# Two-layer max message passing on a graph: a ring of four 12-column parts, and two columns of 48 fetched by TensorE

**Profile.** How to read it: one execution, slowest core, us unless ns; L and a number is a source line. 1 busy time by engine, 2 the same in 40 slices (tenths; PEclk the granted TensorE clock), 3 DMA queues, 4 the chain that set the end, 5 groups by cost and what they waited for, 6 DMA issues and landing times.

```text
span 10826.8 us, 171173 instructions
## 1 busy us (share of the span) xinstructions
PE 4382.5 (40%) x33427; PEld 3313.4 (31%) x33427; DVE 5348.1 (49%) x11325; ACT 2060.8 (19%) x3131; POOL 6856.5 (63%) x6728
## 2 busy tenths in 40 slices
PE   4999999996322222222222223322222222222220
PEld 4999999994211111111111112111111111111110
DVE  7999999993433333333333333333333333333333
ACT  5777777773200000000000000000000000000000
POOL 3333333330477777777777777777777777777776
PEclk9999999997656666666666565566666656666665
DMA  1000000001233333333333332333333333333332
GB/s 38 12 12 13 12 12 12 13 13 38 70 98 91 94 92 92 94 91 99 92 94 94 91 99 78 85 94 91 98 87 98 92 94 94 91 99 93 93 94 79
DMA packets 385907, 792.42 MB, mean 73 GB/s; under 512 B 191418, under 2 KB 208768, under 8 KB 352208
## 3 DMA queue, kind: packets, MB, share of 16 engines
q0 software_dynamic: 214208, 332.02, 14.7%
q10 hardware_dynamic: 54368, 310.44, 7.7%
q1 hardware_dynamic: 117290, 149.49, 4.6%
HBM read 464.95 MB, written 327.92 MB: 73 GB/s over the span
## 4 chain that ended last, share of the span: by engine, by line
PE 24%; POOL 21%; ACTq 20%; issue 15%; DVE 10%; DMA 7%; ACT 1%; DVEq 1%; SPq 0%; POOLq 0%
POOL lower L603 21%; ACTq L438 15%; PE psum L861 14%; PE psum L852 7%; DVE lower L1206 6%; ACTq L434 5%; DMA states<-lower 4%; DMA lower<-table,idx 2%; DVE lower L1198 2%; PE psum L822 1%; PE psum L816 1%; POOL lower L612 1%; DMA lower<-states,lidx 0%; PE psum L911 0%; DMA arena<-in_dst 0%
## 5 line engine op out<-in xcount | busy, mean ns | idle before, releaser
L603 POOL DMA_INDIRECT lower<-table,idx x6120 | 5781.5, 945 | 2231.7 <-issue 1881.3
L939 PE MATMUL psum<-We,lower 128*128 128x384 f32 x3124 | 1624.4, 691 | 4102.7 <-DVE lower L1198 4090.5
L1198 DVE TENSOR_TENSOR lower<-lower,psum 128x384 f32<-128x384 f32 x1564 | 748.7, 547 | 4724.1 <-DMA lower<-table,idx 4724.0
L939 PEld LDWEIGHTS psum<-We,lower 128*128 128x128 f32 x3124 | 848.1, 282 | 4854.2 <-DVE lower L1198 4230.1
L1206 DVE SCALAR_TENSOR_TENSOR lower<-lower,mask 128x96 f32<-128x96 f32 x5988 | 1922.5, 321 | 211.0
L592 POOL DMA_INDIRECT sums_dram<-total,sidx x123 | 301.2, 2449 | 1460.6 <-ACT total L694 1446.3
L1127 DVE TENSOR_TENSOR lower<-ramp_p,p_of 128x4096 bf16<-128x4096 bf16 x492 | 1126.0, 2289 | 64.9 <-PE psum L852 44.2
L852 PE MATMUL psum<-lower 128*128 128x100 bf16 x15744 | 1051.7, 208 | 11.7 <-DVE lower L1127 8.9
L852 PEld LDWEIGHTS psum<-lower 128*128 128x128 bf16 x15744 | 936.5, 98 | 84.3 <-issue 5.5
L861 PE MATMUL psum<-arena 125*128 125x289 bf16 x6200 | 941.3, 288 | 0.0
L702 ACT ACTIVATE mask<-same 128x24 f32 (+1 forms) x262 | 44.3, 216 | 4671.6 <-DVE carry L1210 4615.2
(11 more groups left out here) (194 smaller groups left out, 2348.3 us busy)
## 6 DMA issues: line engine op xcount, KB each, us to landing
states<-lower ACTq DMA_DIRECT2D x260, 1152.0 KB, 4.6
lower<-table SPq DMA_DIRECT2D x8320, 0.4 KB
lower<-table ACTq DMA_DIRECT2D x8320, 0.4 KB
lower<-in_ea_main SPq DMA_DIRECT2D x260, 384.0 KB, 5.7
lower<-table,idx POOLq DMA_INDIRECT x6120
XA<-in_x SPq DMA_DIRECT2D x10, 840.0 KB
table<-arena SPq DMA_DIRECT2D x12, 672.0 KB
nodebc<-nodes_dram SPq DMA_DIRECT2D x123, 64.0 KB, 3.1
```

The source lines that it names most:

```text
L603: pool.indirect_dma_start(out=gbuf[b][:, n, :], out_offset=None, in_=table[:, :], in_offset=bass.IndirectOffsetOnAxis(ap=idx[b][:, n:n + 1 ...
L939: nc.tensor.matmul(bank[q][:, 0:4 * D], ea_q[b][:, q, :], We[k][:, :], start=True, stop=True).then_inc(s_q[k], 1)
L1198: tt(rows, rows, bank[q][:, 0:n * D], ALU.add).then_inc(s_qadd[k], 1)
```

**Old kernel.**

| what | value |
|---|---|
| median of the timed runs | 10836.73 us |
| profiled execution | 10828.5 us (span 10826.8 us) |
| GpSimd (POOL) busy | 6856.5 us, 63% |
| VectorE (DVE) busy | 5348.1 us, 49% |
| TensorE (PE) busy | 4382.5 us, 40% |
| ScalarE (ACT) busy | 2060.8 us, 19% |
| window of 4000 to 5000 us (first max pass) | POOL 751.59 us in 796 instructions, DVE 363.21, PE 229.08, granted clock 0.60, DMA share 0.34 |
| first and last indirect fetch of the max passes | 2806.1 and 10666.3 us |

**Task.**

```
def _egnn_conv(x, src, dst, edge_attr, W_msg, W_edge, W_root, b):
    msg = x[src] @ W_msg + edge_attr @ W_edge
    agg = segment_max(msg, dst, num_segments=x.shape[0])
    agg = where(isneginf(agg), 0.0, agg)
    return agg + x @ W_root + b
h = maximum(_layernorm(x), 0);  x = x + mean_layer(h)
h = maximum(_layernorm(x), 0)
x = x + leaky_relu(_egnn_conv(leaky_relu(_egnn_conv(h, W1...)), W2...))
```

**Modification.** A part is 12 columns and there are four buffers. Of each round of 48 columns, the last column of part 3 is still fetched row by row, but its DMAs are issued in three lots, between the stores. In all rounds but the first of a pass, the last column of parts 0 and 2 is no longer fetched by GpSimd: the message table, kept on chip as three bf16 pieces (`hi_part`, and the middle and low piece in `ml_parts`), is multiplied by one-hots. VectorE makes the one-hots in five pieces of 125 x 640 for each such column (node number divided by 4 against a ramp), TensorE does 25 x 3 products of 384 columns into one bank, and VectorE picks one of four nodes. `own_term` leaves the rounds; the root term is computed with the messages. `split_messages` makes the three pieces ahead of each pass.

```diff
-U = 24
-CLOOPS = EP // (2 * U)
+U = 12
+PARTS = 4
+CLOOPS = EP // (PARTS * U)
+ROWB = PARTS - 1
+ROWH = (3, 3, 2)
+PESET = (0, 2)
+PM = 4
+PG = TILES // PM
+TB = 5
+NB = PG // TB
...
+        POOLU = [U - HWC[b] - PEC[b] for b in range(PARTS)]
...
+        def pe_columns(i, b):
+
+            return 0 if isinstance(i, int) and not 0 < i < CLOOPS else PEC[b]
+        def ahead(i, b):
+
+            return (i, b + 2) if b + 2 < PARTS else (i + 1, b + 2 - PARTS)
...
@@ gpsimd, gather
-                for n in range(min(u, POOLU[b])):
+                for n in range(pool_columns(i, b, u)):
...
@@ scalar, states_pass
+            def split_messages(k):
+                act.wait_ge(s_pe[k], GROUPS + 2)
...
+                        nc.scalar.copy(hi_part[:, at, :], R[:, at, :]).then_inc(s_hi, 1)
...
+                        nc.scalar.copy(ml_parts[:, at, 1, :], sq[n % 2]).then_inc(s_low, 1)
...
-                    fetch_rows(act, mybir.EngineType.Activation, P // 2, s_rowA)
-                    for b in range(2):
-                        store_states(k, i * 2 + b, b, U, i * (2 * U) + b * U)
-                pairs(act, pair, lambda g: own_term(k, g))
+                    for b in range(PARTS):
+                        if b < ROWB:
+                            fetch_rows(act, mybir.EngineType.Activation, P // 2, s_rowA,
+                                       range(sum(ROWH[0:b]), sum(ROWH[0:b + 1])))
+                        store_states(k, i * PARTS + b, b, U, i * (PARTS * U) + b * U)
...
@@ tensor
+            def gather_columns(k, i, b):
+
+                if pe_columns(i, b):
+                    at = columns_before(k, i, b)
+                    e = column_of(b) % 2
+                    to = acc[e][:, 0:PM * D]
+                    pe.wait_ge(s_low, LB * (k + 1))
+                    for j in range(NB):
+                        pe.wait_ge(s_poh, at * NB + (j + 1))
+                        for r in range(TB):
+                            g = j * TB + r
+                            rows = slice(g * PM, (g + 1) * PM)
+                            for m, of in enumerate((hi_part[:, rows, :], ml_parts[:, rows, 0, :], ml_parts[:, rows, 1, :])):
+                                last = nc.tensor.matmul(to, one_hot[e][j][:, r, :], of, start=g == 0 and m == 0,
+                                                        stop=g == PG - 1 and m == 2)
+                    last.then_inc(s_pmm, 1)
...
+                def products(c, i, b, u, col):
+                    edge_products(k, c, i, b, u)
+                    gather_columns(k, *ahead(i, b))
+                chunks(pe, products)
...
@@ vector
+            def one_hots_of(k, i, b):
...
+                    ts(four_u[:, :], srcbc[e][:, :], -1.5, MAGIC4, ALU.add, ALU.add).then_inc(s_ptile, 1)
...
+                    ts(four_b[:, :], four_u[:, :], tile_base[:, 0:1], 1.0, ALU.add, ALU.add).then_inc(s_ptile, 1)
...
+                    for j in range(NB):
+                        tt(one_hot[e][j].rearrange("p g (h e) -> p g h e", e=2),
+                           ramp_p[0:NP, j * TB * PM * 2:(j + 1) * TB * PM * 2]
+                           .rearrange("p (g m e) -> p g m e", m=PM, e=2)[:, :, 0:1, :].to_broadcast([NP, TB, P // 2, 2]),
+                           four_b[:, :].rearrange("p (h e) -> p h e", e=2).unsqueeze(1)
+                           .to_broadcast([NP, TB, P // 2, 2]), ALU.is_equal).then_inc(s_poh, 1)
+
             def chain(k, c, i, b, u, col):
...
+                if pe_columns(i, b):
+                    at = columns_before(k, i, b)
+                    dve.wait_ge(s_pmm, at + 1)
+                    tt(picked[:, :, :], acc[column_of(b) % 2][:, 0:PM * D].rearrange("p (m d) -> p m d", m=PM),
+                       pick[:, bass.ds(i * PCOLS + column_of(b), 1), :].rearrange("p a m -> p (a m)").unsqueeze(2)
+                       .to_broadcast([P, PM, D]), ALU.mult).then_inc(s_pput, 1)
+                    dve.wait_ge(s_pput, at * 3 + 1)
+                    tt(picked[:, 0:2, :], picked[:, 0:2, :], picked[:, 2:4, :], ALU.add).then_inc(s_pput, 1)
+                    dve.wait_ge(s_pput, at * 3 + 2)
+                    dve.wait_ge(s_wrote[b], CHUNKS16[b] * (k - 1) + i * 16)
+                    tt(gbuf[b][:, POOLU[b], :], picked[:, 0, :], picked[:, 1, :], ALU.add).then_inc(s_pput, 1)
+                    dve.wait_ge(s_pput, at * 3 + 3)
+                one_hots_of(k, *ahead(i, b))
+                dve.wait_ge(s_gath[b], gathered_before(k, i, b) + 16 * pool_columns(i, b, u))
...
             def copy_messages(g, s, i):
                 dve.wait_ge(s_pm[1], g + 3)
+                copy(group_of(OWN, g), narrow(6 + s % 2))
                 copy(group_of(R, g), narrow(4 + s % 2)).then_inc(s_pe[1], 1)
...
@@ vector, max_pass
+                split_messages(k)
```

More of the change, by code:

```diff
@@ L110, in gnn_kernel, with spare @@
         dst_i = arena[:, HSW + FJ * CHUNK:HSW + FJ * CHUNK + EP].bitcast(I32)
-        assert FJ * CHUNK + EP <= AW and HSW + AW <= GROUPS * GCOLS + TILES * SW
+        hi_part = arena[0:NP, HI0:MSG_END].bitcast(BF16).rearrange("p (t d) -> p t d", t=TILES)
+        ml_parts = arena[0:NP, ML0:HI0].bitcast(BF16).rearrange("p (t m d) -> p t m d", t=TILES, m=2)
+        taken = [HSW + AW]
+        def spare(words):
+            taken[0] += words
+            assert taken[0] <= MSG_END
+            return arena[:, taken[0] - words:taken[0]]
+        assert FJ * CHUNK + EP <= AW
         same = sb("same", [P, EP])
@@ L117, in gnn_kernel @@
         lower = sb("lower", [P, 2 * OPW + 2 * OTW])
-        gbuf = [lower[:, b * GW:(b + 1) * GW].rearrange("p (u d) -> p u d", u=U) for b in range(2)]
+        gbuf = [lower[:, b * GW:(b + 1) * GW].rearrange("p (u d) -> p u d", u=U) for b in range(PARTS)]
         ohp = [lower[:, b * OPW:(b + 1) * OPW].bitcast(BF16).rearrange("p (k w v) -> p k w v", k=VS // 2, w=P)
@@ L128, in gnn_kernel @@
         featB = [lower[0:D, 1024 + k * 512:1024 + k * 512 + GCOLS] for k in range(2)]
-        assert 2 * OPW + 2 * OTW >= 2 * GW + 2 * EW and FJ * P == 2 * OTW
-        idx = [sb(f"idx{b}", [P, U], I32) for b in range(2)]
-        mask = [sb(f"mask{b}", [P, U]) for b in range(2)]
+        assert 2 * OPW + 2 * OTW >= PARTS * (GW + EW) and FJ * P == 2 * OTW
+        idx = [sb(f"idx{b}", [P, U], I32) for b in range(PARTS)]
+        mask = [sb(f"mask{b}", [P, U]) for b in range(PARTS)]
         rowidx = sb("rowidx", [1, P], I32)
-        ea = [lower[:, 2 * GW + b * EW:2 * GW + (b + 1) * EW] for b in range(2)]
+        ea = [lower[:, PARTS * GW + b * EW:PARTS * GW + (b + 1) * EW] for b in range(PARTS)]
+        slots = lower[:, GW:PARTS * GW].rearrange("p (u d) -> p u d", d=D)
         ea_q = [e.rearrange("p (q c) -> p q c", q=QG) for e in ea]
@@ L137, in gnn_kernel @@
         work = sb("work", [P, 2 * LT * D])
+        stat_words = sb("stat_words", [P, max(TILES * 6, CLOOPS * len(PESET) * PM)])
         nodeA = [work[0:NP, k * GT * D:(k + 1) * GT * D].rearrange("p (t d) -> p t d", t=GT) for k in range(2)]
@@ L140, in gnn_kernel @@
         sq = [work[0:NP, k * LT * D:(k + 1) * LT * D].rearrange("p (t d) -> p t d", t=LT) for k in range(2)]
-        sdg = [sb(f"sdg{k}", [P, 2, CHUNK], I32) for k in range(2)]
-        sdf = [sb(f"sdf{k}", [P, 2, CHUNK]) for k in range(2)]
+        sdg = [spare(2 * CHUNK).bitcast(I32).rearrange("p (n e) -> p n e", n=2) for k in range(2)]
+        sdf = [spare(2 * CHUNK).rearrange("p (n e) -> p n e", n=2) for k in range(2)]
         cidx = [sb(f"cidx{k}", [P, 1], I32) for k in range(2)]
         sidx = [sb(f"sidx{k}", [P, 1], I32) for k in range(2)]
[L145 to L149, removed]
-        ramp_p = sb("ramp_p", [P, 2 * P], BF16)
[L151 to L155, removed]
+        member = spare(CHUNK)
+        srcm = spare(CHUNK)
+        rounded = spare(P)
+        p_of = [spare(P // 2).bitcast(BF16) for k in range(2)]
+        t_of = [spare(P // 2).bitcast(BF16) for k in range(2)]
+        ramp_p = sb("ramp_p", [P, 2 * P], BF16)
+        ramp_t = spare(TILES).bitcast(BF16)
+        pair_i = spare(2 * P).bitcast(I32)
+        nodebc = [spare(P) for k in range(2)]
+        same_node = spare(P)
+        joined = spare(P)
         part = sb("part", [P, SW])
@@ L158, in gnn_kernel @@
         total = [sb(f"total{k}", [P, SW]) for k in range(2)]
[L159 to L162, removed]
+        chunk_of = spare(VB).bitcast(I32)
+        node_of = spare(VB)
+        put_at = spare(VB).bitcast(I32)
+        node_before = spare(VB)
+        OHW = TB * P // 2
+        FREE = PARTS * (GW + EW)
+        PICKS = CLOOPS * len(PESET)
+        one_hot = [[work[0:NP, j * OHW:(j + 1) * OHW] for j in range(NB)],
+                   [lower[0:NP, FREE + j * OHW:FREE + (j + 1) * OHW] for j in range(3)]
+                   + [sb(f"one_hot{j}", [P, OHW])[0:NP, :] for j in range(3, NB)]]
+        one_hot = [[w.bitcast(BF16).rearrange("p (g e) -> p g e", g=TB) for w in of] for of in one_hot]
+        tile_base_i = sb("tile_base_i", [NP, 1], I32)
```

(158 more changed lines are left out.)

136 lines of the change are left out of this document (66 added, 70 removed).

**Predicted.** The prediction took GpSimd's gapless indirect fetches to bound the max passes. From 10837 us it took 320 for fewer fetches and added 128 for hold-ups, 20 for root products and 30 for part boundaries: 10695 us, range 10560 to 10850.

**After the run.** The edit saved 2.4% of the run time.

The changed kernel takes 10578.5 us (median of 4 runs, 10575.2 to 10580.6) against 10836.0 us: a ratio of 0.9762, 95% interval 0.9750 to 0.9774, so 257 us less. The profiled execution has a span of 10573.4 us, 253.4 us less than before.

What follows compares the result with a forecast made beforehand.

Steps and rivals of the forecast that it cites:

- GpSimd sets the pace: Max passes: GpSimd's indirect fetches follow each other without a gap, 1.25 us each, while VectorE and TensorE mostly wait.
- two fetches fewer in 64 rounds of each pass: Max passes: 256 fetches of 1.25 us go, 320 us less, if GpSimd still sets the pace.
- VectorE's bf16 compares hold GpSimd up: Max-pass rounds: five compares delay about two fetches by 0.2 to 0.3 us each, 0.5 us a column, 128 us.
- Root products and copies in the message stage: Message stage: the root products and copies that go into it give back some 20 us.
- Twice as many part boundaries: Max passes: doubling the boundaries between parts gives back some 30 us.
- TensorE fits: Max-pass rounds: 75 products take 15 us a column, 30 us a round, beside 12 us of edge products; clock above 0.6.
- each compare shuts GpSimd out for its whole length: Max passes, strongest way to slower: 2.2 us a column, 560 us in all, ending near 11080 us; slower overall 0.16.
- TensorE stays at 1.2 GHz: Max passes, second way to slower: 60 us a round against 58.7, ending near 11000 us; slower overall 0.16.

**Why the direction and the main mechanism were right, and where the smaller terms missed.**

The kernel is 257 us faster because GpSimd makes 256 indirect fetches fewer, at 1.25 us each, and GpSimd's fetches set the pace of both max passes. With the two columns of each round given back to GpSimd and all else kept, the kernel took 10857.8 us, 279 us more: 319.7 us for the fetches less 40.3 us by which the other fetches became shorter again. That kernel had the four buffers and was 20 us slower than the one before, so the rest of the change gave nothing in sum. With a third more products for each one-hot it took 10582.0 us, no change, so TensorE's work does not decide the time.

Point by point:

- *GpSimd sets the pace; two fetches fewer in 64 rounds of each pass are worth 320 us.* Right. From first to last fetch the passes went from 3847.7 us each to 3697.7 and 3689.7 us.
- *VectorE's bf16 compares hold GpSimd up by 0.5 us a column, 128 us.* The mechanism is right and the size was not. All fetches together grew by 61 us: 40 us of that goes when the one-hot work leaves the rounds, 0.16 us a column, and 21 us stays without it. The trace of the changed kernel shows part of those 21 us beside the split of the message table into its bf16 pieces, where fetches of 1.45 us alternate with 0.94 us ones. The prediction let each burst of five compares delay two fetches by 0.2 to 0.3 us; the rows of the changed kernel show one delayed by 0.28 us and its neighbour untouched. The type bf16, which the prediction names, is not the condition. With the compares in float32 the kernel took 10702.8 us, 124 us more, and the fetches grew by 121 us; those compares are longer, 0.82 instead of 0.49 us. The Trainium skill, SBUF — State Buffer, section Who interferes with whom, says that a VectorE instruction with two SBUF inputs contends with a GpSimd instruction that reads SBUF. This trace agrees: both forms of the compare have two SBUF inputs and both hold the fetch, while none of the 567 fetches that began during an addition of 0.55 us with one input in PSUM took over 0.952 us.
- *Root products and copies in the message stage cost 20 us.* Mis-sized, and the prediction gives no working for it: the first fetch starts 65.9 us later. Without the root products the first fetch came at 2809.4 us and the kernel took 10516.4 us, 62 us less. In the kernel before, 8 products took 1.01 us, so in 25 groups they would be 25 us, an estimate; but the granted clock, 1.00 in this stage before, stayed at 0.50, and a group took 4.15 instead of 1.45 us. The Trainium skill, TensorE: Matmul & The Clock Gate, Part 1, assigns the 2.4 GHz state to a busy TensorE and 1.2 GHz to an idle one. This trace does not agree for this stage: TensorE was busy in all of 57 us at 0.50. Why the clock stayed down is open.
- *Twice as many part boundaries cost 30 us.* They cost nothing: no gap between two fetches of a pass is over 0.33 us in the changed kernel. The prediction also left out a term of the other sign. In the kernel before, 61 gaps at the start of a round were longer than usual, by 49.5 us in all, and 46.8 us of that lay ahead of the 3rd to the 27th round of each pass. The first 25 rounds are the ones in which the root term of one group of nodes was also computed, and ScalarE, whose queue stores the parts, worked on it. The change took the root term out of the rounds and gave them four buffers, and the long gaps went. Neither was run without the other, so which of the two did it is not shown; that the two-buffer kernel had under 3 us of long gaps in all its later rounds speaks for the root term.
- *TensorE fits, 15 us a column, at a higher clock.* Right. The 75 products of a column take 13.7 to 15.3 us from first to last, and the clock in the passes rose from 0.60 to 0.80. The timeline of the changed kernel has a column of 14.37 us:

```profile
4506.46 14.37 PE L1048 MATMUL psum<-arena,work 125*128 125x384 bf16 x75 [9.32 <-DVE work L1339]
```

- *Slower, if each compare shuts GpSimd out for its whole length or TensorE stays at 1.2 GHz.* Neither happened. Even the float32 compares, 3.8 us a burst, held the fetches by 0.6 us a column. The 2.2 us a column in the first of these sums does not follow from the 0.4 us of a compare, five of which are 2.0 us, and that sum leaves out the 20 and 30 us of the other two terms.

The misses do not cancel. Against the forecast the hold-ups took 67 us less, the message stage 46 us more, the boundaries 30 us less, the long gaps that went 50 us less, and the stretches between and behind the passes 11 us less: 112 us less in all, and the measured time is 116 us under the forecast of 10695 us. The fall was 257 us where 142 us were forecast. That the time still lies in the stated range, 18 us above its lower end, is partly luck: the stage that was sized too low took back 46 us of what the other terms had too high.

**What to carry to other kernels.**

Where one engine issues without a gap, the price of an item on it is the start-to-start time (1.25 us here, not the 0.94 us of the fetch alone), and moving items away pays that in full as long as the receiving engine has idle time in the same round; count items first. Then look at what the receiving engines' new work does to the issuer: here the length and number of VectorE operations with two SBUF operands, each of which can hold an indirect fetch that runs into it, in these traces by less than its own length. Work moved into a serial stage in front of a loop is paid there in full, at the clock that this stage then gets, which need not be the one it had: 62 us here. What the same work cost inside the loop has to be looked for too, in the gaps of the engine that sets the pace, round by round.

**What the runs showed of the hardware that was not expected.**

- The granted clock can stay at 0.50 under an unbroken load. In the message stage of the first pass it was 0.50 over 57 us with TensorE busy for 57.00 us of them, in the changed kernel and in the four others that kept the 16 products a group. With 8 products a group it rose to 1.00, in the kernel before and in the changed kernel without the root products. The row count of the products (97 or 96) made no difference.
- In the split of the messages, float32 subtractions of 125x960 take 1.16 us on VectorE, and every other indirect fetch of GpSimd takes 1.45 us. The fetch at 2879.58 us began during such a subtraction and ended 0.8 us after it, while the next one ran. The cast at 2878.31 us, which has one SBUF operand, did not delay the fetch that began at 2878.33 us.
- A VectorE addition with one operand in SBUF and one in PSUM does not hold an indirect fetch: 567 fetches began during one (0.55 us each), and the longest took 0.952 us, where the longest under a bf16 compare of 0.49 us with two SBUF operands took 1.27 us.

The timeline of the changed kernel for the subtractions and the cast:

```profile
2878.31 0.71 DVE L1322 CAST arena<-work 125x960 bf16<-125x960 f32 x1
2878.33 0.94 POOL L693 DMA_INDIRECT lower<-table,idx  x1 [0.30 <-issue]
2879.06 1.16 DVE L1324 TENSOR_TENSOR work<-work,arena 125x960 f32<-125x960 f32 x1
2879.58 1.45 POOL L693 DMA_INDIRECT lower<-table,idx  x1 [0.30 <-issue]
2880.13 1.15 DVE L1318 TENSOR_TENSOR work<-arena 125x960 f32<-125x960 f32 x1
```
